# A decoder block on eight cores: a reordered recurrence, an output tile in two banks, and a product over 77 rows

## The chip, the cores and the metric

One Trainium2 chip, all 8 cores. Each core computes one of 8 batch rows by itself; nothing is exchanged. The time is device microseconds of the slowest core. Engines: PE (TensorE, matmuls), DVE (VectorE), ACT (ScalarE), POOL (GpSimd), SP (SyncE, issues transfers). Every engine runs its own queue in order and waits on semaphores.

## What is computed

For a row of 512 tokens by 512 channels, with a context of 77 tokens by 384:

```python
x = x + time_mix(layernorm(x))        # K, V, R projections, a recurrence over tokens, output Wo
x = x + cross_attention(layernorm(x), ctx_768) # q = xWq+bq, 16 heads of 32, softmax over 77, relu(out W1+b1) W2+b2
x = x + quantized_linear(layernorm(x))         # 8 bits per token and per channel

# the recurrence, for each channel, over tokens t (w = -exp(W)):
y   = (e1 * aa + e2 * v_t) / (e1 * bb + e2)    # e1, e2 from exp(pp - p), exp(U + k_t - p)
aa  = exp(pp + w - p2) * aa + exp(k_t - p2) * v_t
bb  = exp(pp + w - p2) * bb + exp(k_t - p2)
pp  = p2 = max(pp + w, k_t)
# output = (sigmoid(R) * y) @ Wo.T
```

## The kernel before

The tokens are two halves (h = 0, 1) of 256, each two tiles of 128 tokens (s = 0, 1; tiles g = 0 to 3). The channels are four chunks of 128. A unit n = 0 to 7 is one half and one chunk of channels (h = n // 4, d = n % 4): the recurrence runs unit by unit, with channels on the partitions and tokens along the row.

**A unit.** PE makes K, V and R (`project(n)`, L300, 4 matmuls of 256 columns for each; a matmul of fp32 is two passes in the profile). DVE's `maxima` (L604) scans pp, `key_gaps` (L610) subtracts it from K. ACT (`unit_steps`) copies k, takes the exponentials of `eb` and `ea` (the latter written to `bank_m[n % 2]`), copies v, and makes `e2` in two steps. POOL's `gaps` (L1139 `ea`, L1142 `e`), `weigh_values` (L1149 `kv`), `numerator` (L1156 multiply, L1159 add) and `result` (L1165 `rw`) are its part. DVE's `recurrence` scans bb (L624) and aa (L627) and adds the denominator `den` (L632); `gated` (L641) multiplies in the gate, `invert_sum` (L646) is the reciprocal. `den` of unit n waits for `rw` of unit n - 1, as both use one buffer.

**The end of the time mix.** `output(h, s, part)` (L331) multiplies `rw` by Wo, 128x512 a matmul, over the chunks in `part`; DVE's `add_mixed` (L662) adds the tile to x, `statistics` (L572 to L563) give the variance, POOL's `deviations` (L1114) the reciprocal root `rstd`, and `normalize` (L579) makes `xn`. PE transposes `xn` (L342, `transposes(h)`), ACT and DVE split it into `xT_hi` and `xT_lo` (`split_x`, L672), PE makes the queries (L355 to L357), ACT adds the bias (`bias_q`), DVE splits off `q_lo` (`split_q`, L678), and PE makes the scores (L374 to L376). The first half does this while the recurrence of units 5 to 7 still runs. POOL also splits the weights of the queries (`wq_lo`, L1170, four of 128x512) and of the hidden layer (L1189).

**Attention.** `shift`, `highest`, `offsets` (L695) and the exponentials make the softmax, PE transposes the probabilities (L387) into 77 rows, ACT copies them to `probT` (L1010), and `weigh` (L396) multiplies them by `vals`, the context's values, with all 128 rows of both; rows 77 to 127 are zeroed by two memsets of POOL (L1259, L1261).

The order on every engine is written out by hand: in `pe` at L507 to L557, on DVE at L835 to L875, on POOL at L1241 to L1291. On DVE unit 5 begins with the adds and statistics of tiles 0 and 1, then `maxima(6)`, `key_gaps(6)` and both `normalize`, and only then `recurrence(5)`; `bank_out` is the bank of each output tile, and the last one's is `bank_r[1]`.

Of the kernel before, what the change touches and what calls it, by code (L numbers as in the profile page):

```python
# [20 lines left out]
P = 128  # L21
# [61 lines left out]
def decoder(nc, a):  # L83
    with ExitStack() as ctx:
        def sb(name, shape, dt=F32):
            return ctx.enter_context(nc.sbuf_tensor(name, shape, dt))
# [28 lines left out]
        q_lo = sb("q_lo", [P, NC, TT], F32R)  # L115

        stats, mv = sb("stats", [P, 3, NS, 6]), sb("mv", [P, 3, NS, 2])
        last_stats = sb("last_stats", [P, 2, 6])
        vareps, rstd = sb("vareps", [P, 3, NS]), sb("rstd", [P, 3, NS])
        smax, ssum, sinv = sb("smax", [P, SUB, H]), sb("ssum", [P, SUB, H]), sb("sinv", [P, SUB, H])  # L120
        offset = sb("offset", [P, SUB, H])
# [31 lines left out]
        bank_last_qt = bank_s[:, LAST % SUB, :], bank_r[SUB - 1]  # L153
        bank_key = bank_r[1], bank_r[0], bank_s[:, 1, :], bank_s[:, 3, :]
        bank_x2 = (bank_r, bank_m)
        bank_out = (bank_r, (bank_m[0], bank_r[1]))
        bank_pt = [bank_s[:, 0, :], bank_s[:, 1, :], bank_r[0][:]]


# [27 lines left out]

        const_ready, ident_ready, identb_ready = sem("const_ready"), sem("ident_ready"), sem("identb_ready")
        init_ready, wexp_ready, decay_ready = sem("init_ready"), sem("wexp_ready"), sem("decay_ready")
        hi_zeroed, lo_zeroed, vals_zeroed, pt_zeroed = sem("hi_zeroed"), sem("lo_zeroed"), sem("vals_zeroed"), sem("pt_zeroed")  # L190
        wq_hi_ready, w1_hi_ready = sem("wq_hi_ready"), sem("w1_hi_ready")
        wq_ready, w1_ready, w2_hi_ready, w2_ready, wint_ready = (
            sem("wq_ready"), sem("w1_ready"), sem("w2_hi_ready"), sem("w2_ready"), sem("wint_ready"))
# [77 lines left out]
        def _(pe):  # L271
# [48 lines left out]
            def output(h, s, part):  # L320
                r = slice(s * P, (s + 1) * P)
                if 0 in part:
                    if h == 0 and s == 0:
                        pe.wait_ge(wo_loaded, 16)
                    elif h and s == 0:
                        pe.wait_ge(aa_ready, UNITS - 1)
                    elif h:
                        pe.wait_ge(q_lo_ready, NC)
                for d in part:
                    pe.wait_ge(rw_ready, NC * h + d + 1)  # L330
                    last = nc.tensor.matmul(bank_out[h][s][:], rw[:, h, d, r], wo[:, d, :], start=(d == 0),  # L331
                                            stop=(d == NC - 1))
                if NC - 1 in part:
                    last.then_inc(wo_full, 1)
# [44 lines left out]
            def attend(h):  # L379
# [11 lines left out]
                def weigh(i):  # L391
                    pe.wait_ge(pt_copied, PAIRS * h + i + 1)
                    for j in range(2):
                        head = 2 * i + j
                        c, r = head // HC, (head % HC) * HD
                        last = nc.tensor.matmul(bank_s[r:r + HD, 2 + c // 2, (c % 2) * TT:(c % 2 + 1) * TT],  # L396
                                                vals[:, head * HD:(head + 1) * HD], probT[:, i % PT_SLOTS, j, :],
                                                start=True, stop=True)
                    last.then_inc(av_done, 1)

                pe.wait_ge(first_prob_ready, SUB * h + SUB)
                for i in range(len(bank_pt)):

                    if bank_pt[i] is bank_pt[-1]:
                        if h == 0:
                            pe.wait_ge(value_ready, 1)
                            pe.wait_ge(pt_zeroed, 1)
                        else:
                            pe.wait_ge(x2_ready, SUB * (h - 1) + 1)
                    transpose(i)  # L410
# [109 lines left out]
            for part in (range(NC - 1), range(NC - 1, NC)):  # L520
                for s in range(SUB):
                    output(0, s, part)
            project(6)
            transposes(0)
            project(7)
            queries(0)
            output(1, 0, range(SUB))
            scores(0, 0)
# [31 lines left out]
        def _(dve):  # L560
# [4 lines left out]
            def statistics(l, g):  # L565

                n = NS * l + g
                if l == 0:
                    dve.wait_ge(x_loaded[g], 16)
                else:  # L570
                    dve.wait_ge((x1_ready, x2_ready)[l - 1], g + 1)
                nc.vector.bn_stats(stats[:, l, g, :], x[:, g, :]).then_inc(stats_ready, 1)  # L572
                dve.wait_ge(stats_ready, n + 1)
                nc.vector.bn_aggr(mv[:, l, g, :], stats[:, l, g, :]).then_inc(mv_ready, 1)
                add_epsilon(l, g)

# [83 lines left out]
            def add_mixed(g):  # L660
                dve.wait_ge(wo_full, g + 1)
                nc.vector.tensor_tensor(x[:, g, :], x[:, g, :], bank_out[g // SUB][g % SUB][:], ALU.add).then_inc(x1_ready, 1)  # L662

            def add_value_bias():
                dve.wait_ge(value_full, 1)
                dve.wait_ge(vals_zeroed, 1)
                nc.vector.tensor_tensor(vals[0:M, :], bank_r[0][0:M, :], bv[0:M, :], ALU.add).then_inc(value_ready, 1)

            def split_x(h):
# [163 lines left out]
            for g in range(SUB, NS):  # L833
                normalize(0, g)
            for n in range(UNITS):  # L835
                if n == 5:
                    for g in range(SUB):
                        add_mixed(g)
                        statistics(1, g)
                if n == 6:  # L840
                    split_x(0)
                if n + 1 < UNITS:
                    maxima(n + 1)
                    key_gaps(n + 1)
                if n == 5:
                    for g in range(SUB):
                        normalize(1, g)
                recurrence(n)
                gated(n)
                if n == UNITS - 1:  # L850
                    split_q(0)
                invert_sum(n)
                if n == 0:
                    mix(1, (K,))
                if n == 1:
                    mix(1, (V,))
# [4 lines left out]
            statistics(1, SUB)  # L861
            shift(0, 0)
            normalize(1, SUB)
            add_mixed(LAST)
            statistics(1, LAST)
            normalize(1, LAST)
            highest(0, 1)
            split_x(1)
# [48 lines left out]
        def _(act):  # L917
# [85 lines left out]
            def attention(h):  # L1003

                def copy(i):
                    act.wait_ge(pt_full, PAIRS * h + i + 1)
                    need(act, av_done, PAIRS * h + i - PT_SLOTS + 1)
                    if (h, i) == (0, 0):
                        act.wait_ge(pt_zeroed, 1)
                    nc.scalar.activation(probT[0:M, i % PT_SLOTS], bank_pt[i % len(bank_pt)][0:M, :].rearrange(  # L1010
                        "m (j n) -> m j n", j=2), ACT.Copy).then_inc(pt_copied, 1)

# [96 lines left out]
        def _(pool):  # L1109
# [131 lines left out]
            for n in range(UNITS):  # L1241
# [1 line left out]
                    for i in range(2):  # L1243
                        difference(1, i)
                weigh_values(n)
                if n:
                    result(n - 1)
                if n == 2:
                    mix_gate(1)
                if n == 5:  # L1250
                    split_weights(wq_raw, wq_hi, wq_lo, wq_hi_ready, 0, range(NC - 1), wq_ready)
                    for g in range(SUB):
                        deviations(1, g)
                    split_weights(wq_raw, wq_hi, wq_lo, wq_hi_ready, 0, range(NC - 1, NC), wq_ready)
                if n + 1 < UNITS:
                    gaps(n + 1)
                numerator(n)
            split_hidden_weights(range(1))
            nc.gpsimd.memset(probT[:], 0.0).then_inc(pt_zeroed, 1)  # L1259
            pool.wait_ge(aa_ready, UNITS)  # L1260
            nc.gpsimd.memset(vals[:], 0.0).then_inc(vals_zeroed, 1)  # L1261
            for g in range(SUB, NS):
                deviations(1, g)
            pool.wait_ge(xn_ready, 2 * NS)
# [76 lines left out]
```

## Time and profile before

| | |
|---|---|
| Median of 2 runs | 168.47 us (168.38 to 168.55) |
| The profiled execution | 168.58 us; spans of the cores 164.8 to 166.8 us |
| Its slowest core (core 3), span | 166.8 us |
| PE busy | 154.6 us, 93% |
| DVE busy | 118.0 us, 71% |
| POOL busy | 102.7 us, 62% |
| ACT busy | 86.2 us, 52% |
| Transfers | 14.73 MB, mean 88 GB/s |
| Granted PE clock, mean by core | 0.988 to 0.994 |

The span runs from the first to the last instruction of the core. All rows of this document are of the slowest core. A group's time is its busy time; "idle before" is the time in which its engine did nothing ahead of it, with what ended that. Matmuls overlap, so a busy PE isn't PE at its peak.

### The profile page before, as it was taken

The numbers are of one execution on the slowest core, as the hardware profiler recorded it, in microseconds if no ns is written. First come the engines' busy times: TensorE is split into PE (matmuls) and PEld (weight loads), VectorE is DVE, ScalarE is ACT, GpSimd is POOL, SyncE is SP. The second block draws the span as 40 slices with busy tenths as digits, with TensorE's granted clock in tenths as the row PEclk, the third lists the DMA queues.
The fourth block names the chain that finished last, engine by engine and source line by source line (L and its number), as shares of the span: only waits on it lengthen the run. The fifth ranks groups of instructions, "written<-read, shape, count | busy, mean of one in ns | idle before, by whom it ended". The sixth has DMA issues, their size and how long they took to land.

```text
span 166.8 us, 2731 instructions; the slowest of 8 cores (164.8 to 166.8 us)
## 1 busy us (share of the span) xinstructions
PE 154.6 (93%) x942; PEld 127.4 (76%) x942; DVE 118.0 (71%) x227; ACT 86.2 (52%) x228; POOL 102.7 (62%) x123
## 2 busy tenths in 40 slices
PE   6799999999999799989899999999999999999850
PEld 6698888878747589664689679998886799789630
DVE  0775899999968999999789468738583640058880
ACT  8085672848730626577275689395426357600300
POOL 1368888999889857693559951919237015654170
PEclk9999999999999999999999999999999999999995
DMA  5999999991000001965000200000000000002012
GB/s 128 221 324 323 296 329 344 225 320 51 4 0 0 0 0 20 245 242 126 0 0 4 65 0 0 6 0 0 0 0 4 0 0 0 4 28 98 0 60 67
DMA packets 7741, 14.73 MB, mean 88 GB/s; under 512 B 688, under 2 KB 1456, under 8 KB 7728
## 3 DMA queue, kind: packets, MB, share of 16 engines
q1 hardware_dynamic: 7584, 14.54, 29.2%
q8 instruction: 7, 0.11, 0.3%
q14 instruction: 6, 0.05, 0.2%
q10 hardware_dynamic: 144, 0.02, 0.1%
HBM read 13.51 MB, written 1.05 MB: 87 GB/s over the span
## 4 chain that ended last, share of the span: by engine, by line
PE 61%; DVE 21%; issue 8%; ACT 3%; DMA 2%; POOL 2%; DVEq 0%; POOLq 0%; ACTq 0%
PE bank_s L300 12%; PE bank_m L422 5%; PE bank_m L423 5%; PE bank_m L424 5%; PE bank_r L331 4%; PE bank_r L460 4%; PE bank_r L461 4%; PE bank_r L462 4%; PE bank_s L387 3%; PE bank_s L396 3%; DMA x<-in_x 2%; DVE sums L624 2%; DVE pp L604 2%; DVE den L632 2%; DVE xn L579 2%
## 5 line engine op out<-in xcount | busy, mean ns | idle before, releaser
L300 PE MATMUL bank_s<-xm,w_mix 128*128 128x256 f32 x192 | 42.4, 380 | 0.1
L300 PEld LDWEIGHTS bank_s<-xm,w_mix 128*128 128x128 f32 x192 | 36.2, 190 | 5.7 <-issue 0.5
L1203 POOL TENSOR_TENSOR h_lo<-ht,h_hi 128x512 fp32r<-128x512 f32 x8 | 10.8, 1355 | 21.0 <-ACT h_hi L1038 20.9
L1114 POOL TENSOR_TENSOR rstd<-vareps,neghalf 128x1 f32<-128x1 f32 x12 | 7.4, 621 | 19.3 <-DVE vareps L563 15.9
L422 PE MATMUL bank_m<-oT_hi,w_hi 128*128 128x256 f32 x64 | 18.4, 287 | 0.0
L423 PE MATMUL bank_m<-oT_lo,w_hi 128*128 128x256 f32 x64 | 17.9, 280 | 0.0
L424 PE MATMUL bank_m<-oT_hi,w_lo 128*128 128x256 f32 x64 | 17.9, 280 | 0.0
L937 ACT ACTIVATE k<-bank_s 128x256 f32<-128x256 f32 x8 | 3.1, 385 | 23.5 <-DVE eb L610 23.5
L997 ACT ACTIVATE prob<-bank_s,offset 128x77 f32<-128x77 f32 x32 | 9.9, 335 | 7.4 <-DVE offset L695 7.4
L1189 POOL TENSOR_TENSOR w_lo<-w_raw,w_hi 128x512 fp32r<-128x512 f32 x8 | 11.6, 1472 | 1.9 <-ACT w_hi L960 1.2
L422 PEld LDWEIGHTS bank_m<-oT_hi,w_hi 128*128 128x128 f32 x64 | 12.0, 188 | 0.9 <-issue 0.8
L646 DVE RECIPROCAL den<-den 128x256 f32<-128x256 f32 x7 | 12.3, 1753 | 0.2
L423 PEld LDWEIGHTS bank_m<-oT_lo,w_hi 128*128 128x128 f32 x64 | 12.1, 188 | 0.0
L424 PEld LDWEIGHTS bank_m<-oT_hi,w_lo 128*128 128x128 f32 x64 | 12.0, 188 | 0.0
L460 PE MATMUL bank_r<-w_hi,h_hi 128*128 128x512 f32 (+1 forms) x32 | 12.0, 375 | 0.0
L461 PE MATMUL bank_r<-w_hi,h_lo 128*128 128x512 f32 (+1 forms) x32 | 11.8, 368 | 0.0
L462 PE MATMUL bank_r<-w_lo,h_hi 128*128 128x512 f32 (+1 forms) x32 | 11.7, 365 | 0.0
L1010 ACT ACTIVATE probT<-bank_s 77x512 f32<-77x512 f32 x12 | 6.7, 590 | 8.1 <-PE bank_s L387 8.1
L810 DVE TENSOR_TENSOR x<-x,xn 128x512 f32<-128x512 f32 x2 | 2.3, 1190 | 11.9 <-POOL xn L1225 11.9
L331 PE MATMUL bank_r<-wo,rw 128*128 128x512 f32 x24 | 10.6, 592 | 0.0
L572 DVE BATCH_NORM_STATS2 stats<-x 128x6 f32<-128x512 f32 x11 | 7.6, 692 | 3.8 <-DMA x<-in_x 3.5
L1033 ACT ACTIVATE ht<-bank_m,columns 128x256 f32<-128x256 f32 x16 | 6.7, 471 | 6.1 <-PE bank_m L424 6.1
(188 smaller groups left out, 425.1 us busy)
## 6 DMA issues: line engine op xcount, KB each, us to landing
w_raw<-in_xW SPq DMA_DIRECT2D x2, 2048.0 KB, 15.3
w_mix<-in_w_mix SPq DMA_DIRECT2D x12, 256.0 KB, 8.5
x<-in_x SPq DMA_DIRECT2D x4, 256.0 KB, 6.1
wo<-in_WoT SPq DMA_DIRECT2D x1, 1024.0 KB, 12.3
wq_raw<-in_xWq SPq DMA_DIRECT2D x1, 1024.0 KB, 14.9
ctx_wk<-in_ctx_wk SPq DMA_DIRECT2D x3, 296.0 KB, 6.4
wv<-in_xWv SPq DMA_DIRECT2D x1, 768.0 KB, 16.0
out<-x SPq DMA_DIRECT2D x3, 256.0 KB, 2.1
```

The lines of the kernel that those rows point to most:

```text
L300: last = nc.tensor.matmul(bank_unit(m, n % 2), w_mix[:, d, m, c, :], xm[:, h, m, c, :], start=(c == 0), stop=(c == NC - 1))
L331: last = nc.tensor.matmul(bank_out[h][s][:], rw[:, h, d, r], wo[:, d, :], start=(d == 0), stop=(d == NC - 1))
L422: nc.tensor.matmul(out, w1_hi[:, c, cols], oT_hi[:, c, :], start=(c == 0), stop=False)
L423: nc.tensor.matmul(out, w1_hi[:, c, cols], oT_lo[:, c, :], start=False, stop=False)
L424: last = nc.tensor.matmul(out, w1_lo[:, c, cols], oT_hi[:, c, :], start=False, stop=(c == NC - 1))
L460: nc.tensor.matmul(bank[:, cols], h_hi[:, e, r], w2_hi[:, e, cols], start=(e == 0), stop=False)
L461: nc.tensor.matmul(bank[:, cols], h_lo[:, e, r], w2_hi[:, e, cols], start=False, stop=False)
L462: last = nc.tensor.matmul(bank[:, cols], h_hi[:, e, r], w2_lo[:, e, cols], start=False, stop=(e == NF - 1))
L646: nc.vector.reciprocal(inverse(n), den[:]).then_inc(inv_ready, 1)
L997: last = nc.scalar.activation(prob[:, s, head], bank_s[:, c, col:col + M], ACT.Exp, scale=SCALE, bias=offset[:, s, head:head + 1], accum_o ...
L1189: nc.gpsimd.tensor_tensor(w1_lo[:, i, cols], w1_raw[:, i, cols], w1_hi[:, i, cols].bitcast(F32), ALU.subtract).then_inc(w1_ready, 1)
L1203: nc.gpsimd.tensor_tensor(h_lo[:, 2 * i:2 * i + 2, :], ht[:, i % H_SLOTS], h_hi[:, 2 * i:2 * i + 2, :].bitcast(F32), ALU.subtract).then_in ...
```

## The change

On PE, `project(7)` is cut: K and V stay after `project(6)`, R goes behind `transposes(0)`. The last output tile (half 1, tile 1) is made in two halves of 256 columns, in `bank_r[1]` and `bank_m[1]`, each with its own signal, after a wait for the last `rw`. On DVE the order around units 5 to 7 changes, the last add and its statistics are done by halves (`add_last_mixed`). On POOL the order in unit 5 changes and unit 6 has no `result` of its own before it; both memsets go. The values' product reads 77 rows only. The waits for the memsets go with them; the values' bias add, whose target lies over `ea` and `kv`, waits for the last aa instead.

```diff
@@ PE: output, the last tile
+                if SUB * h + s == LAST:
+                    pe.wait_ge(rw_ready, UNITS)
+                    for bank, cols in zip(bank_last_out, COLS):      # bank_last_out = bank_r[1], bank_m[1]
+                        for d in part:
+                            last = nc.tensor.matmul(bank[:, cols], rw[:, h, d, r], wo[:, d, cols], start=(d == 0), stop=(d == NC - 1))
+                        last.then_inc(wo_full, 1)
+                    return
@@ PE: weigh
-                                                vals[:, head * HD:(head + 1) * HD], probT[:, i % PT_SLOTS, j, :],
+                                                vals[0:M, head * HD:(head + 1) * HD], probT[0:M, i % PT_SLOTS, j, :],
@@ PE: order
             project(6)
+            project(7, (K, V))
             transposes(0)
-            project(7)
+            project(7, (R,))
             queries(0)
@@ DVE
+            def add_last_mixed():
+                for i, (bank, cols) in enumerate(zip(bank_last_out, COLS)):
+                    dve.wait_ge(wo_full, LAST + i + 1)
+                    nc.vector.tensor_tensor(x[:, LAST, cols], x[:, LAST, cols], bank[:, cols], ALU.add).then_inc(x1_ready, 1)
+                    dve.wait_ge(x1_ready, LAST + i + 1)
+                    nc.vector.bn_stats(half_stats[:, i, :], x[:, LAST, cols]).then_inc(stats_ready, 1)
+                dve.wait_ge(stats_ready, NS + LAST + 2)
+                nc.vector.bn_aggr(mv[:, 1, LAST, :], half_stats[:]).then_inc(mv_ready, 1)
+                add_epsilon(1, LAST)
@@ DVE: add_value_bias
-                dve.wait_ge(vals_zeroed, 1)
+                dve.wait_ge(aa_ready, UNITS)
@@ DVE: order
             for n in range(UNITS):
+                if n < 5:
+                    maxima(n + 1)
+                    key_gaps(n + 1)
+                recurrence(n)
+                gated(n)
+                if n == 6:
+                    split_x(0)
+                    maxima(n + 1)
+                    key_gaps(n + 1)
+                if n == UNITS - 1:
+                    split_q(0)
+                invert_sum(n)
                 if n == 5:
                     for g in range(SUB):
                         add_mixed(g)
                         statistics(1, g)
-                if n == 6:
-                    split_x(0)
-                if n + 1 < UNITS:
                     maxima(n + 1)
                     key_gaps(n + 1)
-                if n == 5:
                     for g in range(SUB):
                         normalize(1, g)
-                recurrence(n)
-                gated(n)
-                if n == UNITS - 1:
-                    split_q(0)
-                invert_sum(n)
...
-            add_mixed(LAST)
-            statistics(1, LAST)
+            add_last_mixed()
@@ POOL: order
                 weigh_values(n)
-                if n:
+                if n and n != 6:
                     result(n - 1)
...
                 if n == 5:
-                    split_weights(wq_raw, wq_hi, wq_lo, wq_hi_ready, 0, range(NC - 1), wq_ready)
+                    numerator(n)
+                    split_weights(wq_raw, wq_hi, wq_lo, wq_hi_ready, 0, range(2), wq_ready)
+                    result(n)
+                    split_weights(wq_raw, wq_hi, wq_lo, wq_hi_ready, 0, range(2, NC), wq_ready)
                     for g in range(SUB):
                         deviations(1, g)
-                    split_weights(wq_raw, wq_hi, wq_lo, wq_hi_ready, 0, range(NC - 1, NC), wq_ready)
                 if n + 1 < UNITS:
                     gaps(n + 1)
-                numerator(n)
+                if n != 5:
+                    numerator(n)
             split_hidden_weights(range(1))
-            nc.gpsimd.memset(probT[:], 0.0).then_inc(pt_zeroed, 1)
-            pool.wait_ge(aa_ready, UNITS)
-            nc.gpsimd.memset(vals[:], 0.0).then_inc(vals_zeroed, 1)
```

## Rows read from the trace of the kernel before

**Rows 1.** The page, busy tenths of PE in 40 slices of the span

```profile
PE   6799999999999799989899999999999999999850
```

**Rows 2.** PE's waits from 50 to 100 us: in total, times, longest

```profile
PE bank_r L342 <- DVE xn L579: 1.1, 1, 1.1
PE bank_m L342 <- DVE xn L579: 0.6, 1, 0.6
PE bank_s L374 <- DVE q_lo L678: 0.5, 1, 0.5
```

**Rows 3.** Timeline of PE: start, duration, instruction, count, idle before

```profile
50.82 5.34 PE L300 MATMUL bank_s<-xm,w_mix 128*128 128x256 f32 x24
57.30 1.09 PE L342 MATMUL bank_r<-ident,xn 128*128 128x128 f32 x8 [1.13 <-DVE xn L579]
...
69.04 1.88 PE L331 MATMUL bank_m<-wo,rw 128*128 128x512 f32 x4
...
74.89 3.60 PE L331 MATMUL bank_r<-wo,rw 128*128 128x512 f32 x8
...
91.52 1.11 PE L396 MATMUL bank_s<-probT,vals 128*32 128x256 f32 x8
```

**Rows 4.** Timeline of DVE, 50 to 79 us

```profile
50.17 0.69 DVE L662 TENSOR_TENSOR x<-x,bank_r 128x512 f32<-128x512 f32 x1 [1.68 <-PE bank_r L331]
...
54.48 0.75 DVE L604 TENSOR_TENSOR_SCAN pp<-decay,pp,bank_s 128x256 f32<-128x256 f32 x1 [0.76 <-PE bank_s L300]
...
55.60 1.64 DVE L579 TENSOR_SCALAR xn<-x,mv,rstd 128x512 f32<-128x512 f32 x2
...
61.02 1.22 DVE L672 TENSOR_TENSOR xT_lo<-bank_r,xT_hi 128x512 fp32r<-128x512 f32 x2
62.16 0.74 DVE L604 TENSOR_TENSOR_SCAN pp<-decay,pp,bank_s 128x256 f32<-128x256 f32 x1
...
65.53 1.75 DVE L646 RECIPROCAL den<-den 128x256 f32<-128x256 f32 x1
...
67.76 0.73 DVE L627 TENSOR_TENSOR_SCAN sums<-bank_m,sums,kv 128x256 f32<-128x256 f32 x1
68.41 0.89 DVE L632 TENSOR_TENSOR den<-e,sums 128x256 f32<-128x256 f32 x1
...
69.67 1.65 DVE L678 SCALAR_TENSOR_TENSOR q_lo<-bank_r,columns,q_hi 128x256 fp32r<-128x256 f32 x4
...
78.53 0.69 DVE L662 TENSOR_TENSOR x<-x,bank_r 128x512 f32<-128x512 f32 x1 [0.27 <-PE bank_r L331]
```

**Rows 5.** Timeline of POOL, 49 to 96 us

```profile
49.25 3.72 POOL L1170 TENSOR_TENSOR wq_lo<-wq_raw,wq_hi 128x512 fp32r<-128x512 f32 x3
...
66.31 0.74 POOL L1149 TENSOR_TENSOR kv<-eb,v 128x256 f32<-128x256 f32 x1
67.36 0.75 POOL L1165 TENSOR_TENSOR rw<-num,den 128x256 f32<-128x256 f32 x1 [0.32 <-DVE den L646]
68.28 0.74 POOL L1156 TENSOR_TENSOR num<-e,v 128x256 f32<-128x256 f32 x1 [0.17 <-POOL rw L1165]
69.09 0.79 POOL L1159 TENSOR_TENSOR num<-num,sums 128x256 f32<-128x256 f32 x1
...
73.57 1.81 POOL L1259 MEMSET probT<- 128x2048 f32 x1
...
92.20 3.49 POOL L1189 TENSOR_TENSOR w_lo<-w_raw,w_hi 128x512 fp32r<-128x512 f32 x2
```

**Rows 6.** Whole trace, by line: count, duration in ns (min/median/max), or busy time, mean

```profile
L632 DVE TENSOR_TENSOR den<-e,sums x8: 394/460/892, 22.7 to 68.4; 128x256 f32<-128x256 f32 x8
L695 DVE TENSOR_SCALAR offset<-smax x4: 164/1053/1124, 74.8 to 114.3; 128x16 f32<-128x16 f32 x4
L667 DVE TENSOR_TENSOR vals<-bank_r,bv x1: 676/676/676, 89.9 to 89.9; 77x512 f32<-77x512 f32 x1
L1114 POOL TENSOR_TENSOR rstd<-vareps,neghalf x12: 544/553/786, 5.6 to 158.5; 128x1 f32<-128x1 f32 x12
L1139 POOL TENSOR_TENSOR ea<-pp 128x256 f32<-128x256 f32 x8 | 4.9, 614 | 2.5 <-DVE pp L604 2.4
```

More of the change, by code:

```diff
@@ L117, in decoder @@
         stats, mv = sb("stats", [P, 3, NS, 6]), sb("mv", [P, 3, NS, 2])
-        last_stats = sb("last_stats", [P, 2, 6])
+        half_stats = sb("half_stats", [P, 2, 6])
         vareps, rstd = sb("vareps", [P, 3, NS]), sb("rstd", [P, 3, NS])
@@ L155, in decoder @@
         bank_x2 = (bank_r, bank_m)
-        bank_out = (bank_r, (bank_m[0], bank_r[1]))
+        bank_out = (bank_r, (bank_m[0], None))
+        bank_last_out = bank_r[1], bank_m[1]
         bank_pt = [bank_s[:, 0, :], bank_s[:, 1, :], bank_r[0][:]]
@@ L189, in decoder @@
         init_ready, wexp_ready, decay_ready = sem("init_ready"), sem("wexp_ready"), sem("decay_ready")
-        hi_zeroed, lo_zeroed, vals_zeroed, pt_zeroed = sem("hi_zeroed"), sem("lo_zeroed"), sem("vals_zeroed"), sem("pt_zeroed")
+        hi_zeroed, lo_zeroed = sem("hi_zeroed"), sem("lo_zeroed")
         wq_hi_ready, w1_hi_ready = sem("wq_hi_ready"), sem("w1_hi_ready")
@@ L406, in attend @@
                             pe.wait_ge(value_ready, 1)
-                            pe.wait_ge(pt_zeroed, 1)
                         else:
@@ L572, in statistics @@
                 nc.vector.bn_stats(stats[:, l, g, :], x[:, g, :]).then_inc(stats_ready, 1)
-                dve.wait_ge(stats_ready, n + 1)
+                dve.wait_ge(stats_ready, n + 1 + (l == 2))
                 nc.vector.bn_aggr(mv[:, l, g, :], stats[:, l, g, :]).then_inc(mv_ready, 1)
@@ L1007, in copy @@
                     need(act, av_done, PAIRS * h + i - PT_SLOTS + 1)
-                    if (h, i) == (0, 0):
-                        act.wait_ge(pt_zeroed, 1)
                     nc.scalar.activation(probT[0:M, i % PT_SLOTS], bank_pt[i % len(bank_pt)][0:M, :].rearrange(
```

## The prediction

> **What bounds the kernel.** I read first the page's slices of 4.17 us [rows 1]: TensorE (PE) is at 9 tenths nearly throughout, and between 54 and 83 us three slices fall to 7, 8 and 8. So the kernel is bound by PE's queue, and only a gap in that queue is worth anything. Then the list of PE's waits of 50 to 100 us [rows 2], which names the three: 1.1 us before the transposes of the first half's normalized tokens (L342 into `bank_r`, waiting for `xn`), 0.5 before the first scores (L374, waiting for `q_lo`), 0.6 before the second transposes (L342 into `bank_m`, `xn` again). These 2.2 us are what the change works on. Then the timelines of PE [rows 3], VectorE (DVE) [rows 4] and GpSimd (POOL) [rows 5], to see what is late behind each gap.
>
> Gap 1: DVE does add, statistics, maxima(6) and key gaps(6), and only then the two `xn` (55.60, 1.64 us for two), which end at 57.24 [rows 4]. PE had finished unit 6 at 56.16 (50.82+5.34) and waits 1.13 [rows 3]. Gap 2: PE is at the scores at 70.92 (69.04+1.88) [rows 3]. `q_lo` ends at 71.32 (69.67+1.65) behind gated(7), which is behind den(7) (68.41, 0.89 us), behind aa(7) (67.76) [rows 4]. Gap 3: PE ends the last output tile at 78.49 (74.89+3.60), the add that waits for it starts at 78.53, and statistics, `rstd` and `xn` follow [rows 3, 4].
>
> **Part 1: R of unit 7 behind the transposes, and recurrence(5) ahead of the adds.** PE now has K and V of unit 7 to do after unit 6: the 24 passes of unit 6 take 5.34 us, some 0.22 each, so 16 take 3.5, and PE comes to the transposes at 56.2+3.5 = 59.7 [rows 3]. DVE: it is free at 48.49 (50.17 less its wait of 1.68). Maxima and key gaps cost 1.12 (54.48 to 55.60); these with recurrence and gate 3.37 (62.16 to 65.53), so recurrence and gate of unit 5 cost 2.25, and the reciprocal 1.75, less some 0.1 of overlap: 52.4. Two adds with statistics took from 50.17 to 53.72 (54.48 less its wait of 0.76), 3.55: 55.9. Maxima(6) and key gaps(6) 1.1: 57.0 [rows 4]. `xn` needs `rstd` from POOL, and POOL, done with rw(4) at 49.25, now does the numerator (0.74+0.79, 1.6 with its gap, by the one at 68.28): 50.85, two `wq_lo` (3.72/3 = 1.24 each): 53.3, rw(5) 0.7: 54.0, two `wq_lo`: 56.5 [rows 5], two `rstd` (0.55 each): 57.6 [rows 6]. So the second `xn` ends at about 58.4 and PE does not wait: gap 1 goes, 1.13 us, with 1.3 us to spare. PE would then be at the first scores at 70.92 - 1.13 = 69.8. Were the cover gone, each us of `xn` past 59.7 would cost one.
>
> **What is late next.** gaps(6) on POOL stands behind this queue: `ea`, 0.61 [rows 6], at 57.6 to 58.2. Behind it wait ScalarE's exponential and copy of v (0.4 each, an estimate from DVE's 0.41 for the same 256 columns), then kv(6) 0.74: 59.8. DVE, free since 58.4, waits for that: aa(6) 0.65 (67.76 to 68.41), den and gated 0.9: 61.35. Now split_x(0), which the change puts behind gated(6): 1.14 (61.02 to 62.16), so maxima(7) starts at 62.5 against 62.16 before: 0.3 later [rows 4, 5]. PE does transposes (0.9) and R (8 passes, 1.7) from 59.7 and starts the queries at 62.3, with the first half of `xT_lo` that is there at 61.9: hidden, by 0.4 us. From maxima(7) POOL goes through ea, e, the numerator of 6 and kv(7), which ended at 67.05 (66.31+0.74) [rows 5]: now 67.35. rw(6), which had to wait 0.32 for the reciprocal [rows 5], follows at once, since reciprocal(6) is now 2 us earlier, ahead of recurrence(7): it ends at 68.05 (before 68.11). DVE's aa(7) started at 67.76, set by reciprocal(6) and bb(7); now by kv(7): 67.4, and den(7) at 68.05.
>
> **The small term that decides.** Den(7) took 0.89 us against a median of 0.46 [rows 6], because POOL's multiply (68.28 to 69.02) had begun 0.13 before it (68.41); it ended 0.28 after the multiply [rows 4, 5]. In the new order den(7) is issued at 68.05 and POOL's multiply 0.17 after rw(6), at 68.22. So DVE is first and den takes 0.45: it ends at 68.5, before 69.30. From there to the end of `q_lo` it was 71.32-69.30 = 2.02: now 70.5, gain 0.8. `q_hi` is no bound: PE ends the queries 1.13 earlier, so ScalarE has all four by 69.0. If POOL is first after all, den ends at 68.22+0.74+0.28 = 69.24, `q_lo` at 71.2: gain 0.1. I take 0.8, as the order is 0.17 us clear, and keep 0.1. PE then waits 0.7 instead of 0.5 at the scores; gap 1 has partly moved there. SP's transfer of `w2_raw`, which waits for the last R, is issued about 1 us earlier; nothing asks for it before 97 us.
>
> The Trainium skill ("SBUF — State Buffer", Who interferes with whom) says that a VectorE instruction with two SBUF inputs and a GpSimd one that reads SBUF exclude each other, and whichever starts first holds the port pair to its end. By that rule den's 0.89 is the wait for the multiply, and the trace agrees; it gives the same two outcomes, not a third.
>
> **Part 2: last output tile in two banks.** The half tiles need no wait that the whole did not have: the second bank was last used by rw(7), which d = 3 of the tile before waits for too. Behind `q_lo` everything (scores, reciprocal(7), rw(7), highest, offsets, add(2), `xn`(2)) moves by the same amount on DVE and PE. For the last tile PE does 8 passes of 512 columns in 3.6 us; 16 of 256 at unit 6's 0.22 are 3.5 [rows 3]: no difference that I can count. DVE: one add and one statistics of 512 columns cost 0.72 each, 1.44 from 78.53. Two of each of 256 cost four times 0.45 (0.41 as in `q_lo`, 1.65 for four, and a gap) = 1.8, but DVE, free 0.27 earlier, can start at 78.26 (half the tile is done on PE since 76.7): 80.06 instead of 79.97 [rows 3, 4]. Bounds: +0.2, and -0.6 (the first pair wholly hidden). Between them I take zero, near the count. Gap 3 thus stays near 0.5.
>
> **Part 3: memsets dropped, 77 rows.** POOL's memset of `probT` takes 1.81 us from 73.57 [rows 5], at a time when POOL has nothing urgent. Only DVE could feel it: offset, a tiny operation that comes in this stretch, takes between 0.16 and 1.12 us [rows 6]. I count 0.1 gained on DVE, bounds 0 and 0.9, near the low end since the add behind offset overlaps it. The product's matmuls stream the same 256 columns. Whether the number of rows matters no row of PE shows; the nearest are DVE's, 0.68 for the add over 77x512 and 0.69 for the add over 128x512 [rows 4, 6]. I take 0. The values' bias add, which waited for the memset of `vals`, now waits for aa(7), 20 us before it is due: nothing. If time went with rows, the 64 matmuls, spaced 0.14 (8 in 1.11) [rows 3], 9 us together, would give back 40%, 3.6 us; no row points that way, and I hold it out of the range.
>
> The Trainium skill ("TensorE: Matmul & The Clock Gate", Why this matters for your kernels) says a single matmul of 32 rows takes the time of one of 128. By it this part gives nothing.
>
> **Sum.** 0.8 (q_lo) + 0.1 (memsets) + 0 = 0.9 us. The profiled execution took 168.58, span 166.8 and 1.8 around it; less 0.9 it is 167.7, with a span of 165.9. The median 168.47 is 0.1 lower: 167.6. After 83 us the same full queue of PE follows [rows 1], and a shift is passed on whole.
>
> **Rivals.**
> - Den(7) still behind POOL's multiply: gain 0.1+0.1 = 0.2, 168.3. For it: the margin is 0.17 us, and my chain has ten steps. Chance 0.24.
> - PE's queue is the only bound: if POOL's chain is faster than counted by 0.7 (ScalarE and POOL overlap more), `q_lo` is ready at 69.8 and not 71.32: 1.5, with 0.1: 166.9. Against it: kv(6) needs four `wq_lo`, two `rstd` and `ea`, all in order. 0.14.
> - Slower: the four `wq_lo` now lie ahead of both `rstd` and `ea`(6). A pair of those of the hidden weights, of the same shape, took 3.49, 1.74 each (92.20) [rows 5], beside DVE's work. At that length POOL is 2.0 later: the second `xn` ends at 60.4 and PE waits 0.7 again; maxima(7) is 2.3 later than before, rw(6) ends at 70.05 and den at 70.5, against 69.30: +1.2, less 0.1 for the memset: 169.6. It decides from about 0.9 us of lateness in POOL's queue, 0.22 per `wq_lo`. Against it: DVE then does reciprocal, adds and statistics, and the four took 1.24 beside the same adds before. 0.13.
> - The change does nothing (both gaps refill exactly): in the first rival's place.
> - My forecast, with its own range 167.2 to 168.0: 0.45. The rest, 0.04, elsewhere.
>
> The range goes from 166.8 to 168.6: it takes in the first rival and most of the second, and leaves out most of the slower one. Faster or slower by over 2% (3.4 us, about what a measurement of this kernel can tell from no change) would need something no row shows: 0.02 and 0.02.
>
> **What would show it.** No wait at the first L342; `xn` ended by 59.7. Maxima(7) at 62.5. Den(7) near 0.45 us long, and `q_lo` ended 0.7 us after PE is ready. PE's wait at the second L342 between 0.4 and 0.6. The product's matmuls still 8 in 1.1 us. A den of 0.9 gives the first rival, no wait at L374 the second, `rstd` later than 58.4 the third.

## The result: 166.24 us, a larger gain than was predicted

| | before | after |
|---|---|---|
| Median | 168.41 us (6 runs, five of them 168.04 to 168.55) | 166.24 us (7 runs, 165.91 to 166.47) |
| Ratio, 95% interval | | 0.9871 (0.9854 to 0.9888) |
| The profiled execution | 168.58 us | 166.01 us |
| Spans of the cores | 164.8 to 166.8 us | 162.9 to 163.8 us |
| PE, DVE, POOL busy (slowest core) | 154.6, 118.0, 102.7 us | 155.0, 117.6, 100.4 us |

The change gains 2.17 us at the median, 1.3%. Predicted was 167.6, a gain of 0.9, with a range down to 166.8. In some executions of any of these kernels (179.53 us once before the change, two of e7's four, all of e8's) one die shows a lower granted clock and takes longer; ratios leave these out, and of e8 only cores at the full clock are read. The rows below are of the slowest core after the change, core 5, unless another is named.

PE's waits of 50 to 100 us after the change (in total, times, longest):

```profile
PE bank_s L382 <- DVE q_lo L697: 0.7, 1, 0.7
PE bank_m L350 <- DVE xn L587: 0.4, 1, 0.4
PE bank_s L404 <- ACT probT L1029: 0.2, 1, 0.2
```

Against [rows 2] the first wait of 1.1 us is gone, the one for `q_lo` has grown from 0.5 to 0.7, and the one for the last `xn` has gone from 0.6 to 0.4: together 1.1 us less. The timelines of DVE, POOL and PE in the same stretch, one fence each:

```profile
57.13 1.35 DVE L587 TENSOR_SCALAR xn<-x,mv,rstd 128x512 f32<-128x512 f32 x2
...
62.55 0.73 DVE L612 TENSOR_TENSOR_SCAN pp<-decay,pp,bank_s 128x256 f32<-128x256 f32 x1
...
67.27 0.75 DVE L635 TENSOR_TENSOR_SCAN sums<-bank_m,sums,kv 128x256 f32<-128x256 f32 x1 [1.30 <-POOL kv L1168]
68.02 0.42 DVE L640 TENSOR_TENSOR den<-e,sums 128x256 f32<-128x256 f32 x1
...
68.82 1.65 DVE L697 SCALAR_TENSOR_TENSOR q_lo<-bank_r,columns,q_hi 128x256 fp32r<-128x256 f32 x4
...
74.00 0.17 DVE L714 TENSOR_SCALAR offset<-smax 128x16 f32<-128x16 f32 x1
...
77.21 0.41 DVE L676 TENSOR_TENSOR x<-x,bank_r 128x256 f32<-128x256 f32 x1
...
79.96 0.55 DVE L587 TENSOR_SCALAR xn<-x,mv,rstd 128x512 f32<-128x512 f32 x1 [0.67 <-POOL rstd L1133]
```

```profile
67.19 0.74 POOL L1184 TENSOR_TENSOR rw<-num,den 128x256 f32<-128x256 f32 x1
68.10 0.93 POOL L1175 TENSOR_TENSOR num<-e,v 128x256 f32<-128x256 f32 x1 [0.17 <-DVE sums L635]
```

```profile
50.76 8.80 PE L301 MATMUL bank_s<-xm,w_mix 128*128 128x256 f32 x40
59.40 1.04 PE L350 MATMUL bank_r<-ident,xn 128*128 128x128 f32 x8
...
70.53 0.41 PE L382 MATMUL bank_s<-keys_hi,q_hi 128*128 128x308 f32 x1 [0.70 <-DVE q_lo L697]
...
80.56 1.09 PE L350 MATMUL bank_m<-ident,xn 128*128 128x128 f32 x8 [0.36 <-DVE xn L587]
...
90.47 1.11 PE L404 MATMUL bank_s<-probT,vals 77*32 77x256 f32 x8
```

All of it is where the prediction put it: the pair of `xn` ends at 58.48 (predicted 58.4), maxima(7) starts at 62.55 (62.5), den(7) at 68.02 and takes 0.42 (68.05 and 0.45), `q_lo` ends at 70.47 (70.5). So the gain of 0.9 is there, and another 1.3 must lie elsewhere.

**Where the rest lies.** A single core's times carry an offset of some tenths, so I take means over the eight cores of the profiled execution: the end of the last `q_lo` before the first scores, the end of the last `xn` before 84 us, the end of DVE's last operation, and the span.

| mean of 8 cores, us | `q_lo` ends | last `xn` ends | last DVE operation ends | span | span behind it |
|---|---|---|---|---|---|
| before | 70.91 | 81.15 | 161.89 | 166.01 | 4.12 |
| after | 70.19 | 80.23 | 160.91 | 163.54 | 2.63 |
| difference | 0.72 | 0.92 | 0.98 | 2.47 | 1.49 |

From `xn` to the last operation both need 80.7 us: a shift is passed on whole to there. (Three of the kernels below, e1, e2 and e9, do up to there what the changed one does, and such means differ by up to 0.35 us between them.) Then 1.49 us more come from behind the last operation, where only the two stores of the last tile's halves are left. SP's waits there, of the kernel before (core 3) and after (core 5):

```profile
SPq L84 <- DMA out<-x: 3.3, 1, 3.3
```

```profile
SPq L84 <- DMA out<-x: 1.6, 1, 1.6
```

Over all cores this wait was 2.1 to 3.5 us before and 1.4 to 1.6 after. The transfers of core 3 from 157 to 167 us, before and then after, say what is different: the first line is the busy tenths in slices of 0.25 us, the last line the pair of final stores with its median time from issue to landing.

```profile
DMA  0000000000000000000299404997100000000000
...
q14 instruction: 1, 0.01, 1.2%
...
out<-x SPq DMA_DIRECT2D x2, 128.0 KB, 2.8
```

```profile
DMA  0000000000008960296920000000100000000000
...
q14 instruction: 1, 0.01, 0.3%
...
out<-x SPq DMA_DIRECT2D x2, 128.0 KB, 1.8
```

On each core one packet of the instruction queue q14, 0.01 MB, comes near the end. Before the change it appears between 162.6 and 164.4 us, among the store's packets or ahead of the last few of them (1.2% of 16 engines' 10 us is 1.9 us on one engine). After, on this core, it comes at 164.0 alone and takes 0.5 us; by then the store has landed, and the core's last instruction has ended too, at 162.9. So it is on all cores: the packet starts 1.0 to 1.2 us behind the end of the span, and the page, which counts within the span, has one packet fewer (before, then after):

```profile
q14 instruction: 6, 0.05, 0.2%
```

```profile
q14 instruction: 5, 0.04, 0.1%
```

The change drops two memsets, and with them two instructions of POOL: the compiled program has 195 of them before and 193 after (the traces hold one fewer of each). So I formed this theory: which of POOL's instructions asks for the next block of instructions is fixed by its number in the program; with two fewer, the request comes behind the last store instead of into it. The rivals: the reordering gains it all, the split does, or the memsets' work cost time by itself.

The Trainium skill ("Advanced Engine Details and Errata", ISA Cache) says that an engine's instructions come in lines of 256 and that only two lines are held. The Trainium skill ("DMA: Bandwidth & Descriptors", Queues, rings and completion order) says that row 14 of the queues is the runtime's own, for refills among others, and that each DMA engine takes turns between its queues packet by packet. The trace agrees with the row's number; the 256 and the turns no run here shows, and e1 below shows all of one engine's store packets behind the one instruction packet.

### The profile page after: what moved, and what is told of

Same layout as the page of the kernel before. It is cut to its first block, busy times and chain, and to the rows that moved or that the text cites. A ratio compares the mean times of both kernels' runs of the same rounds, so it can differ in the third digit from the quotient of the medians.

```text
span 163.8 us, 2745 instructions; the slowest of 8 cores (162.9 to 163.8 us)
## 1 busy us (share of the span) xinstructions
PE 154.8 (94%) x950; PEld 129.1 (79%) x950; DVE 117.7 (72%) x229; ACT 86.5 (53%) x228; POOL 100.4 (61%) x121
## 4 chain that ended last, share of the span: by engine, by line
PE 54%; DVE 19%; issue 10%; POOL 8%; ACT 4%; DMA 2%; POOLq 0%; DVEq 0%; ACTq 0%
PE bank_s L301 5%; PE bank_m L429 5%; PE bank_m L430 5%; PE bank_m L431 5%; PE bank_r L468 4%; PE bank_r L467 4%; PE bank_r L469 4%; PE bank_s L395 3%; PE bank_s L404 3%; DVE pp L612 2%; DMA x<-in_x 2%; DVE den L654 2%; POOL wq_lo L1189 2%; POOL rstd L1133 2%; DVE den L640 2%
## 5 line engine op out<-in xcount | busy, mean ns | idle before, releaser
L580 DVE BATCH_NORM_STATS2 stats<-x 128x6 f32<-128x512 f32 x10 | 6.9, 691 | 3.7 <-DMA x<-in_x 3.5
L1213 POOL TENSOR_TENSOR prob<-prob,sinv 128x616 f32<-128x616 f32 x4 | 6.1, 1525 | 5.3 <-DVE sinv L733 5.3
```

## The experiments

A run's ratio is against the kernel before on the same chip. "Last" is the end of DVE's last operation, "behind" is the span less that, both means of eight cores in the profiled execution; "packet" is where the last q14 packet starts, over the cores. "Outside" is the time of an execution less its slowest core's span. e1 to e4 ran on one chip, e5 to e8 on a second, e9 to e11 on a third; the kernel before took 169.0 to 169.2 us there and 168.41 beside the changed one, so medians are compared within such a group only. Kernels that differ in nothing that matters have ratios 0.4% apart (after and e9).

| run | POOL instructions | ratio (95%) | last | behind | final pair lands in | packet | outside |
|---|---|---|---|---|---|---|---|
| before | 195 | 1 | 161.89 | 4.12 | 2.3 to 2.9 | 162.6 to 164.4 | 1.7 to 1.8 |
| after | 193 | 0.9871 (0.9854 to 0.9888) | 160.91 | 2.63 | 1.8 to 2.0 | 164.0 to 165.0 | 2.2 |
| e1 | 195 | 0.9946 (0.9924 to 0.9968) | 161.17 | 4.39 | 2.4 to 3.2 | 162.0 to 164.1 | 1.8 |
| e2 | 193 | 0.986 (0.9822 to 0.9897) | 161.11 | 2.59 | 1.8 to 1.9 | 163.9 to 165.2 | 2.1 to 2.2 |
| e3 | 193 | 0.989 (0.9869 to 0.991) | 161.92 | 2.62 | 1.8 to 2.0 | 165.3 to 166.0 | 2.2 |
| e5 | 195 | 0.9951 (0.9928 to 0.9974) | 161.16 | 4.48 | 2.7 to 3.1 | 162.1 to 163.9 | 1.8 |
| e6 | 193 | 0.987 (0.9838 to 0.9902) | 161.22 | 2.58 | 1.8 to 2.0 | 164.5 to 165.5 | 2.2 |
| e7 | 203 | (below) | 161.90 | 2.63 | 1.8 to 2.1 | 126.6 to 127.4 | 1.8 |
| e9 | 194 | 0.9835 (0.9811 to 0.9859) | 161.26 | 2.93 | 1.8 to 2.0 | 164.6 to 165.3 | 1.8 to 1.9 |
| e10 | 193 | 0.982 (0.979 to 0.985) | 160.72 | 2.67 | 1.8 to 2.1 | 163.9 to 164.9 | 2.1 to 2.2 |
| e11 | 193 | 0.9813 (0.9788 to 0.9838) | 160.74 | 2.62 | 1.8 to 2.0 | 163.9 to 165.1 | 2.2 to 2.3 |

The last column holds a part that the spans don't show: with 193 instructions about 0.4 us more lies outside the span, in every execution. The packet comes there behind the core's end, but it does so in e9 as well, which hasn't the 0.4; what costs it isn't shown.

**e1: the changed kernel with two instructions of POOL more**, waits for signals raised long before, where the memsets stood.

```diff
             split_hidden_weights(range(1))
+            for _ in range(2):
+                pool.wait_ge(const_ready, 4)
+                pool.wait_ge(ident_ready, 1)
```

> The kernel after, with two waits put into POOL's queue where the memsets stood; both are satisfied long before, so that POOL's queue is as long as before the change (two instructions more than after). In the kernel before, the last store takes 2.3 to 2.9 us from issue to landing and one packet of instructions (queue q14) lies inside it; after, 1.8 to 2.0 us, the packet behind its end. Theory I (POOL's number of instructions decides when the packet comes): the packet is back inside the store, the store takes 2.5 us or more, the time is 0.7 to 0.9 us above that of the kernel after (166.24), so 166.9 to 167.2. Theory II (another engine's number, or the store is shorter for another reason, such as how the cores' stores fall beside each other): 166.1 to 166.5, store 1.8 to 2.0 us.

Median 168.27 us, 1.8 more than e2 on the same chip (166.45), which is the changed kernel for POOL; 0.7 to 0.9 was expected. Nothing in the work has changed and DVE's last operation ends within 0.3 us of the changed kernel's. Of the gain of 1.3% there is 0.5% left, which is what the new order alone earns (e5). The transfers of its core 3 in two stretches, 163.4 to 164 us and 164 to 165 us (the second fence), show the mechanism most plainly:

```profile
DMA  0000000000000000000000000090000000000000
...
q14 instruction: 1, 0.01, 9.1%
```

```profile
DMA  0000000000000000000000000010110102001010
...
DMA packets 7, 0.01 MB, mean 7 GB/s; under 512 B 0, under 2 KB 7, under 8 KB 7
...
q1 hardware_dynamic: 7, 0.01, 2.4%
```

The store's other packets are through by 162.9 us. Then the instruction packet appears at 163.8, and only from 164.6 do packets of the store follow, sparse, one at a time: seven in this stretch, eleven more to 165.4. The first line of the stretch from 165 to 166 us:

```profile
DMA packets 11, 0.01 MB, mean 9 GB/s; under 512 B 2, under 2 KB 11, under 8 KB 11
```

SP waits for the last of them: 4.0 us on this core. They are one DMA engine's share, by their number: the three stores of the last 10 us have 432 packets, 48 of them under 512 B, so the final pair has 288 with 32 small ones, and a sixteenth of it is 18 with 2. Before the change core 7 has 18 packets left behind its instruction packet as well. So one of 16 engines is late with all that it has of the pair, and the pair is complete only then. It moves nothing for 0.9 us ahead of the instruction packet either; what holds it then isn't shown.

**e2: one instruction more on ScalarE (as many as before the change)**, the other engine whose count the change alters downward.

```diff
                     need(act, av_done, PAIRS * h + i - PT_SLOTS + 1)
+                    if (h, i) == (0, 0):
+                        act.wait_ge(const_ready, 4)
```

> The kernel after, with one wait more in ACT's queue, satisfied long before, where the wait for the memset stood: ACT's queue is as long as before the change. Theory I (POOL's number decides): 166.1 to 166.5, last store 1.8 to 2.0 us. Theory III (ACT's number decides): packet inside the last store, store 2.5 us or more, 166.9 to 167.2.

Median 166.45 us, the packet and the store as in the changed kernel. ScalarE's number isn't what moves the packet; POOL's does (e1).

**e3: part 3 alone**: the kernel before without the two memsets and their waits, and with 77 rows.

```diff
-            nc.gpsimd.memset(probT[:], 0.0).then_inc(pt_zeroed, 1)
-            pool.wait_ge(aa_ready, UNITS)
-            nc.gpsimd.memset(vals[:], 0.0).then_inc(vals_zeroed, 1)
```

> The kernel before, with part 3 of the change alone: no memsets, no waits for them, the product over 77 rows. By the prediction: 0.1 us gained, 168.3. By the theory that fewer instructions take the packet out of the last store: the computing ends within 0.15 us of before, the last store takes 1.8 to 2.0 us and not 2.8, and the time falls by 0.8 to 1.0 us, to 167.4 to 167.6. If matmuls over 77 rows were shorter, L396 would show it: less than 8 in 1.11 us.

DVE on core 5:

```profile
74.90 0.17 DVE L694 TENSOR_SCALAR offset<-smax 128x16 f32<-128x16 f32 x1
...
78.57 0.69 DVE L661 TENSOR_TENSOR x<-x,bank_r 128x512 f32<-128x512 f32 x1 [0.39 <-PE bank_r L331]
```

Median 167.16 us, 1.1% by the ratio, and more than the 0.8 to 1.0 us expected. The last operation ends where it did before (161.92 against 161.89), though offset takes 0.17 us here and not 1.02: what DVE saves it waits longer for PE's last output tile, 0.39 instead of 0.27 [rows 4]. All of the gain of this part is behind the last operation. There the mean core gains 1.5 us and the slowest more, as the late store also spread the cores: their spans were 164.8 to 166.8 us and are 164.2 to 165.0 here, and the time is that of the slowest.

**e5: part 1 alone**: the kernel before with the new order on PE, DVE and POOL (as in the change's diff), memsets, 128 rows and whole last tile kept.

> The kernel before with only the reordering: TensorE's K and V of projection 7 ahead of the transposes, VectorE's recurrence 6 ahead of the first adds, the tokens' low part ahead of the last maxima, GpSimd's order; both memsets, 128 rows and the whole last tile stay, and GpSimd keeps its 195 instructions. Theory (the forecast's term of 0.8 us holds, and the rest of the gain lies in the last store): the wait of TensorE for the tokens' transposes is gone, low part of the query ready near 70.5 us, last computation 0.8 to 1.1 us earlier than before, but the last pair of stores still takes 2.3 to 2.9 us from issue to landing with the instruction packet among its packets; time 167.2 to 167.8 against 168.4 to 169.0, ratio 0.993 to 0.996. Rival (the whole gain of 2.2 us is in the reordering): ratio 0.987, last store at 1.8 to 2.0 us.

Median 168.27 us; the ratio is in the range expected. PE's waits, and the stores from 157 to 168 us:

```profile
PE bank_s L374 <- DVE q_lo L679: 0.6, 1, 0.6
PE bank_m L342 <- DVE xn L580: 0.6, 1, 0.6
```

```profile
out<-x SPq DMA_DIRECT2D x2, 128.0 KB, 3.1
```

The last operation ends 0.73 us earlier (161.16), which is the forecast's q_lo term of 0.8; behind it nothing is gained.

**e6: the changed kernel with the last output tile whole again.** One bank (`bank_r[1]`), one add, one statistics.

```diff
-            add_last_mixed()
+            add_mixed(LAST)
+            statistics(1, LAST)
```

> The changed kernel with the last output tile undone: one bank, one add, one statistics of 512 columns. GpSimd still has 193 instructions. Theory (forecast's term 0 for the split): last xn of VectorE within 0.15 us of the changed kernel's, time 166.1 to 166.6, ratio to before 0.985 to 0.988. Rival (the split brought part of the unforeseen gain): 0.3 us or more of VectorE's wait for the bank comes back, ratio 0.989 or more.

Median 166.77 us; its ratio can't be told from the changed kernel's. The timelines can tell more: from the end of `q_lo` to the end of the last `xn` there are 10.25 us here, 10.24 before the change and in e3, and 10.04 after it. The split gains up to 0.2 us there (10.11 in e1 and e9), and PE's wait for `xn` is 0.6 without it and 0.4 with it. It lets through what e3 could not use, as no wait for the whole tile is left. Costed at 0, expected within 0.15: a small miss.

**e7: the kernel before with eight idle instructions of POOL more.**

```diff
             nc.gpsimd.memset(vals[:], 0.0).then_inc(vals_zeroed, 1)
+            for _ in range(8):
+                pool.wait_ge(const_ready, 4)
+                pool.wait_ge(ident_ready, 1)
```

> The kernel before plus eight instructions of GpSimd that wait for semaphores long since raised, behind the memsets (203 in all); all work unchanged. Theory (what counts is where the instruction packet lands): it is fetched some instructions of GpSimd earlier, at 150 to 160 us, so ahead of the last store; the pair of stores lands in 1.8 to 2.1 us as in the changed kernel, and the time falls by 1.0 to 1.5 us to 167.0 to 167.8 although work was only added; ratio 0.990 to 0.994. Rival (more instructions on GpSimd cost time by themselves, or the packet has nothing to do with it): ratio 1.000 or more, last pair still 2.3 us or more.

It took 166.90 and 167.05 us, beside 168.71 to 169.41 for the kernel before on the same chip: about 2 us less, for a kernel that only does more (two executions are too few for an interval). 1.0 to 1.5 was expected. Its last operation ends at 161.90, exactly as before; the store takes 1.8 to 2.1 us. The transfers of core 3 from 126 to 128 us:

```profile
DMA packets 1, 0.01 MB, mean 4 GB/s; under 512 B 0, under 2 KB 0, under 8 KB 0
...
q14 instruction: 1, 0.01, 1.5%
```

The packet has moved forward by 36 us, further than expected, into a stretch without other transfers. That is the decisive run: neither fewer instructions nor less work is needed, only that the packet isn't in the last store.

**e8: den(7) without POOL's multiply beside it**: the kernel before, the multiply of numerator(7) waiting for den(7).

```diff
                 need(pool, rw_ready, n)
+                if n == UNITS - 1:
+                    pool.wait_ge(den_ready, UNITS)
                 nc.gpsimd.tensor_tensor(num[:], e2[:, q], v[:, q], ALU.mult).then_inc(present_ready, 1)
```

> The kernel before with one wait more: GpSimd's multiply of numerator(7) waits for the last den addition of VectorE. Read in the profile's timelines alone. Theory (the den addition of 0.89 us is slow because GpSimd's multiply runs beside it): it takes 0.42 to 0.50 us, the low part of the query is ready 0.4 us earlier and TensorE's wait of 0.46 to 0.5 us for it falls to 0.1 or less. Rival (it is slow by itself at this place): it still takes 0.85 us or more. GpSimd gains an instruction, so the store at the end may change too, and the time isn't what is asked.

DVE on core 1, POOL on core 1, and DVE on core 3:

```profile
68.29 0.40 DVE L632 TENSOR_TENSOR den<-e,sums 128x256 f32<-128x256 f32 x1
...
69.06 1.83 DVE L678 SCALAR_TENSOR_TENSOR q_lo<-bank_r,columns,q_hi 128x256 fp32r<-128x256 f32 x4
```

```profile
68.86 0.73 POOL L1158 TENSOR_TENSOR num<-e,v 128x256 f32<-128x256 f32 x1 [0.87 <-DVE den L632]
```

```profile
68.72 0.87 DVE L678 SCALAR_TENSOR_TENSOR q_lo<-bank_r,columns,q_hi 128x256 fp32r<-128x256 f32 x2
69.79 0.88 DVE L678 SCALAR_TENSOR_TENSOR q_lo<-bank_r,columns,q_hi 128x256 fp32r<-128x256 f32 x2 [0.20 <-ACT q_hi L986]
```

Den takes 0.40 us and not 0.89, so what made it long was the multiply beside it, and on core 1 PE's wait for `q_lo` is gone from the list. `q_lo` ends 0.3 us earlier on the mean of cores 0 to 3, where 0.4 was expected: the four q_lo operations span 1.83 us and not 1.65, as the third waits for ScalarE's `q_hi`. On core 3 that wait shows, 0.20 us, and the first two, beside POOL's multiply, take no longer (0.87) than the last two. And this kernel, with one instruction of POOL more (196), has its packet at 161.8 to 162.9 us on cores 0 to 3 and stores that SP waits only 1.4 to 1.7 us for. The span ends there 2.6 to 3.1 us behind the last operation, against 4.12 before: a packet at the start of the final pair costs half a microsecond at most.

**e9: the changed kernel with one idle instruction of POOL more (194).**

```diff
             split_hidden_weights(range(1))
+            pool.wait_ge(const_ready, 4)
+            pool.wait_ge(ident_ready, 1)
```

> The changed kernel with one instruction of GpSimd more (194), a wait for semaphores long since raised, where the memsets stood. With 193 the last instruction packet lands at 163.8 to 165.0 us, behind the last store, with 195 at 161.8 to 163.8, inside it. Theory (each instruction of GpSimd more brings the packet a step nearer): it lands between, near 163 to 164, in the last packets of the store or just behind them; last pair of stores 1.8 to 2.6 us, time 166.2 to 168, ratio 0.987 to 0.995. Rival (the two memset slots count as a pair, or only work counts): exactly the time of the changed kernel and the packet where it was.

Median 166.39 us, the store as fast as in the changed kernel and the packet at the same place. My theory's step by step was wrong here, and the rival right: 193 and 194 are alike, at 195 the packet comes 1 to 2 us earlier, at 203 some 36. A reading would be that the packet comes when POOL reaches a given number, at a time that depends on its waits. The traces bear it out for 193 to 196, where the packet starts 1.1 us or more behind the 192nd of POOL's instructions in the trace, which in the changed kernel is its last, behind the wait for the stores. In e7 it doesn't hold: there the packet comes when only some 182 of the 202 have started. So POOL's number moves the packet, and by what rule stays open.

**e4 and e10: numerator(6) ahead of gaps(7) on POOL**, in the changed kernel; e10 is e4 again with more rounds.

```diff
+                if n == 6:
+                    numerator(n)
                 if n + 1 < UNITS:
                     gaps(n + 1)
-                if n != 5:
+                if n not in (5, 6):
                     numerator(n)
```

> The kernel after, with numerator(6) ahead of gaps(7) in POOL's queue, in the 3.48 us in which POOL waits for pp(7). In the kernel after aa(7) waits 1.30 us for kv(7), which stands behind numerator(6); PE then waits 0.70 us for q_lo. If POOL's queue is what bounds q_lo, kv(7) comes 1.4 us earlier, rw(6) 1.4 earlier, q_lo is ready when PE is (69.8) and PE's wait falls from 0.70 to 0.1 or less: 0.5 to 0.7 us gained, 165.5 to 165.8. If DVE's own queue bounds it, or the wait moves whole to the second transposes: under 0.2 us gained.

> The changed kernel with GpSimd's numerator(6) ahead of the gaps(7), as e4, in five rounds for a narrower interval. In e4 TensorE's wait of 0.7 us for the query's low part was gone and VectorE's last operation ended 0.36 us earlier on the mean of the cores. Theory: ratio 0.984 to 0.986, 0.2 to 0.4 us under the changed kernel's 0.9871. Rival (what is gained at 70 us is lost again at the second transposes): ratio 0.987.

e4 had a median of 166.66 us and a wide interval, ratio 0.9838 (0.9788 to 0.9888), where 0.5 to 0.7 us were expected; e10 had 165.97, and e9, the changed kernel with one idle instruction, 166.39 on the same chip. POOL no longer does a numerator between `ea`(7) and kv(7), DVE (in e4) waits 0.16 instead of 1.30 us for kv(7), and PE's list of waits (e10) reads:

```profile
PE bank_m L350 <- DVE xn L587: 0.4, 1, 0.4
PE bank_s L404 <- ACT probT L1029: 0.2, 1, 0.2
PE bank_r L363 <- DVE xT_lo L691: 0.2, 1, 0.2
```

PE's wait of 0.7 us at `q_lo` is gone, and `xT_lo` gives 0.2 back. The intervals of the times overlap, but the traces don't: in the three kernels with this order (e4, e10, e11) `q_lo` ends at 69.79 to 69.88 and the last operation at 160.58 to 160.74, in the five without it (after, e1, e2, e6, e9) at 70.19 to 70.46 and 160.91 to 161.26. That is 0.4 to 0.5 us between the means of the two groups, and the two medians differ by 0.4.

**e11: e10 and one pass of the context's values ahead of the second transposes**, to fill PE's last wait for `xn`.

```diff
             scores(0, 1)
+            context_values(range(1, 2))
             transposes(1)
-            context_values(range(1, ND))
+            context_values(range(2, ND))
```

> e10 with one more edit: one pass of the context's values (two remain as five before, now one behind scores(0, 1) and four behind the transposes) is issued ahead of the second transposes, where TensorE waits 0.36 us for the last xn. Theory (TensorE's queue is what is left to shorten, and a wait filled with work of its own is gained whole): the wait for xn falls to 0.1 us or less, the last operation of VectorE is 0.3 us earlier than in e10, ratio 0.982 to 0.984. Rival (something behind the transposes, such as ScalarE's split of the tokens or the offset at 83 us, sets the time): ratio as e10, and the wait appears again between 80 and 100 us.

```profile
PE bank_s L395 <- DVE prob L740: 0.3, 1, 0.3
PE bank_s L404 <- ACT probT L1030: 0.2, 1, 0.2
PE bank_r L363 <- DVE xT_lo L692: 0.2, 1, 0.2
PE bank_m L363 <- DVE xT_lo L692: 0.2, 1, 0.2
```

Median 166.08 us, the last operation at 160.74 against 160.72: nothing. The wait for `xn` is filled, and 0.2 us come back at the queries and 0.3 at the probabilities' transposes (L395), which DVE is late for. From the second `xn` on DVE is as late as PE, by these waits. The rival was right.

## Why the prediction missed

- **Part 1, gap 1 and what is late next: right.** The times that the prediction gave up to `q_lo` came within 0.15 us on core 5, but for PE's first transpose (59.40 for 59.7). PE's wait there is gone.
- **The small term that decides: right in its mechanism, and nearly in size.** 0.8 us was predicted; the eight cores' mean says 0.72, e5 0.74 at `q_lo`, and e1, e2, e6 and e9, which have the same order, 0.45 to 0.61. Den took 0.42 us with DVE first, and it was POOL's multiply that then took 0.93 instead of 0.74. e8 shows the cause by itself.
- **Part 2, taken as 0: up to 0.2 us short**, inside its bounds of +0.2 and -0.6. The first half's add begins at 77.21 without a wait for PE, as the row above shows.
- **Part 3, 0.1 for the memset beside offset: too much.** e3 shows 0 on the path by itself, offset's 0.85 us less notwithstanding; with the split it is part of the 0.2 above. The product over 77 rows: of PE's records eight still take 1.11 us, so rows don't matter, as taken.
- **The sum of these three, 0.9, was right for the path up to DVE's last operation**, which ends 0.98 us earlier (0.63 to 0.78 by e1, e2 and e9).
- **The step that failed is the last sentence of the sum: "After 83 us the same full queue of PE follows, and a shift is passed on whole."** To the last operation this held (80.7 to 80.8 us in all kernels). But the end of the span isn't the last operation: behind it stood 4.12 us, of which 1.49 were an instruction packet in the last store. No term spoke of it, and the 1.8 us around the span, which the sum carried over as they were, became 2.2. I had counted the POOL instructions that go by their work and not by their number. No rival named it either; that PE's queue is the only bound would have given 166.9 by another way, and it isn't what happened: `q_lo` wasn't ready at 69.8.

The parts add up: 0.98 + 1.49 = 2.47 us of mean span. The slowest core's span falls by more, from 166.8 to 163.8, and 0.4 of that comes back outside the span: 2.6 us between the two profiled executions, 2.17 between the medians.

## What to carry to other kernels

Read the last stretch too: how long after the last computation the span ends, whether the final store lands as fast as the same store elsewhere, and whether a packet of an instruction queue lies in it. If one does, try another number of instructions on an engine: here POOL's moved it, and idle instructions were as good as fewer. And when two orders differ by some tenths of a microsecond, keep that number equal, or what you measure is the packet.

## What the runs showed of the hardware

- An instruction packet that falls into the final store of 256 KB makes it land in 2.3 to 3.2 us instead of 1.8 to 2.1, and SP's wait for it goes from 1.4 to 1.6 us up to 2.1 to 4.0. One of the 16 DMA engines is late with its 18 packets of the pair. That costs about 1.5 us of the mean core's span, and 1.8 us of the time between e1 and e2.
- Eight instructions that do nothing made the kernel before about 2 us faster (e7); two that do nothing made the changed one 1.8 us slower (e1 beside e2).
- With 193 instructions on POOL 2.1 to 2.3 us of the time lay outside the slowest core's span, with any other number 1.7 to 1.9.
- DVE's addition and POOL's multiply on 128x256 in each other's way: the one that starts second is the one that is long (DVE 0.89 instead of 0.40 to 0.45, or POOL 0.93 instead of 0.74).
